# Splitting the value matmuls of causal attention by key halves, around the next scores

## The chip, the cores and the metric

The kernel runs on the 8 cores of one Trainium2 chip, one sequence of the batch on each core. The metric is the device time of the slowest core in microseconds (us).

## The reference

One transformer layer for eight sequences of 2048 tokens, 1024 wide. A modulation vector per sequence gives the scales and shifts `sa, ca, ga, sb, cb, gb`. Then:

```
h = layernorm(x) * (1 + ca) + sa
k, q, v = W_K h, W_Q h, W_V h            (16 heads of 64)
attn = softmax(causal(q k^T) / sqrt(64))
x = x + ga * W_O (attn v)
h = layernorm(x) * (1 + cb) + sb
x = x + gb * (shared_ffn(h) + routed_ffn(h))   (top 1 of 8 experts)
```

What the change touches is `attn v`, the sum over keys of the attention weights times the values.

## The kernel before, in words

Each core works through its sequence in stages: modulation and layer norm, the value projection, attention with the query and key projections inside it, the output projection, the second norm with the router, and the feed-forward part. All engines follow orders written out by hand, tied together by semaphores.

**Steps of attention.** The 16 heads are taken as 8 pairs (`fc`). For each pair there are four blocks of 512 queries (`qc`), and for each block the blocks of 128 keys (`pc`) that the causal mask lets through: 4, 8, 12 and 16 steps, 40 to a head pair, 320 in all (`STEPS`, line 32). In the last four steps of a query block the key block lies on the diagonal, and only 512, 384, 256 and 128 of the queries are computed.

**One step.** `scores` (line 554; matmuls at 565) takes two matmuls, one for each head. The contraction is over the 64 features of a head, so each uses 64 of the 128 rows of the array: head 0 the first half, head 1 the second. They write the two banks of one of two score buffers `S2`. ScalarE exponentiates both heads in one instruction (line 884 for full steps, 887 for the narrower ones) into one of four buffers `PT`. On the diagonal GpSimd (POOL) zeroes the masked part of `PT` (line 1340). `values` (line 572) takes two matmuls of all 128 keys, one for each head (lines 589 and 594), with 64 value columns and 64 columns of ones beside them, so that the sum of the weights comes out as well. They add to the two banks of `z2` through all steps of the query block.

**Order on TensorE.** In round i of the loop behind line 601 stand `scores(i + 2)`, then `values(i - 1)`, and after the value steps listed in `FILL` (line 31) one projection unit:

```
FILL = (3, 7, 11, 17, 23, 29, 35, 39)
scores(i + 2)
values(i - 1)
if (i - 1) % NPAIR in FILL: unit(nu)
```

A unit (line 494, matmuls at 506) is eight matmuls of 128 rows and 512 columns that make 512 tokens of the queries or keys of the next head pair. So the first seven head pairs carry eight units each, 56 in all, four of them at the end of a query block, and the eighth head pair carries none.

**Waits around a step.** Scores of step k wait until the exponential of step k - 2 has freed the score buffer. The values of step k wait for its exponential, on the diagonal for POOL's mask, and in the first step of a query block for VectorE, which copies `z2` out in two halves (`keep_z`, line 1045; `stA` at 1050, then `stB` at 1052): the matmul of head 0 waits for the first copy, that of head 1 for the second. The exponential of step k waits for the scores of step k and for the values of step k - 4. VectorE also copies out each unit (`keep_unit`), scales the results (`scale_z`, for which ScalarE inverts the sums at 872 and 875), and does side work on modulation and output weights (`side_work`, line 1071; for g below 20). SP loads for that side work, and POOL issues the loads of projection weights and some casts from memory to memory, at counts of finished scores.

**After attention.** SP loads the input rows again once all scores are done; the output projection (`project_o`) and the second norm wait for the last values.

Of the kernel before, what the change touches and what calls it, by code (L numbers as in the profile page):

```python
# [19 lines left out]
NB = S // 128  # L20
# [5 lines left out]
VW = 192  # L26
# [5 lines left out]
STEPS = [(fc, qc, pc) for fc in range(FC) for qc in range(NTC)  # L32
         for pc in range(4 * qc + 4)]
# [18 lines left out]
def diag_of(i):  # L52

    return sum(1 for (_f, qc, pc) in STEPS[:i] if pc >= 4 * qc)
# [37 lines left out]
def build_nc():  # L92
# [46 lines left out]
    def at(name, shape, dtype, offset):  # L139
        return nc.alloc_sbuf_tensor_at(name, shape, dtype, offset=offset)  # L140
# [7 lines left out]
    Vb = at("Vb", [128, FC * NB * VW], BF16, R1)  # L148
# [22 lines left out]
    PT = [at(f"PT{i}", [128, 1024], BF16, R6 + 2 * KB * i) for i in range(4)]  # L171
# [65 lines left out]
    with ExitStack() as top:  # L237
        def sem(name):
            return top.enter_context(nc.semaphore(name))
# [3 lines left out]
        z2 = top.enter_context(nc.psum_tensor("z2", [128, 1024], F32))  # L243
# [33 lines left out]

        p_s, a_exp, g_sel, p_pv, v_za, v_zb = (sem(n) for n in (
            "p_s", "a_exp", "g_sel", "p_pv", "v_za", "v_zb"))
        v_sum, a_lz, a_rz, v_zn, v_wo = (sem(n) for n in (  # L280
            "v_sum", "a_lz", "a_rz", "v_zn", "v_wo"))

# [64 lines left out]
        with nc.Block() as blk:  # L347
# [132 lines left out]
            def _(e):  # L480

                e.wait_ge(g_ones, 1)
                for n in range(2 * DC):
                    v, c = n // DC, n % DC
                    e.wait_ge(v_dg, n + 1)
                    for hf in range(2):
# [4 lines left out]
                            start=True, stop=True, skip_group_check=True)  # L491
                    mm.then_inc(p_bc, 1)

                def unit(u):
                    fc, k = u // 8, u % 8
                    tc, kind = k // 2, k % 2
                    if u >= 2:
                        e.wait_ge(v_u, u - 1)
                    if k == 0:
                        e.wait_ge(ld_qk[fc % 2], 16 * (fc // 2 + 1))  # L500
                    if fc == 0 and kind == 0:
                        e.wait_ge(a_T, 4 * tc + 4)
                    o = (u % 2) * 512
                    for dc in range(DC):
                        c = (kind * DC + dc) * 128
                        mm = e.matmul(ut[:, o:o + 512],  # L506
                                      wqk[fc % 2][:, c:c + 128],
                                      Hb[:, dc * S + tc * 512:
                                         dc * S + (tc + 1) * 512],
                                      start=(dc == 0), stop=(dc == DC - 1),  # L510
                                      skip_group_check=True)
                    mm.then_inc(p_u, 1)
# [20 lines left out]
                for t in range(NB):  # L533
# [3 lines left out]
                    o = (t % 2) * 512  # L537
# [16 lines left out]
                def scores(i):  # L554
                    fc, qc, pc = STEPS[i]
                    c = max(0, pc * 128 - qc * 512)
                    if i < 2:
                        e.wait_ge(a_v, NB - 1 + i)
                    else:
                        e.wait_ge(a_exp, i - 1)  # L560
                    if pc == 0:
                        e.wait_ge(v_u, 8 * fc + 2 * qc + 2)
                    for h in range(2):
                        r = slice(64 * h, 64 * h + 64)
                        mm = e.matmul(  # L565
                            S2[i % 2][:, 512 * h + c:512 * h + 512],
                            Kb[fc % 2][r, pc * 128:(pc + 1) * 128],
                            Qb[fc % 2][r, qc * 512 + c:(qc + 1) * 512],
                            start=True, stop=True, skip_group_check=True)
                    mm.then_inc(p_s, 1)  # L570

                def values(i):
                    fc, qc, pc = STEPS[i]
                    g = fc * NTC + qc
                    c = max(0, pc * 128 - qc * 512)
                    last = pc == 4 * qc + 3
                    e.wait_ge(a_exp, i + 1)
                    if pc >= 4 * qc:
                        e.wait_ge(g_sel, diag_of(i) + 1)
                    if pc == 0:  # L580
                        if g == 0:
                            e.wait_ge(a_T, NB)
                            e.wait_ge(g_one, 1)
                        else:
                            e.wait_ge(v_za, g)


                    o = (fc * NB + pc) * VW
                    e.matmul(z2[:, c:512], Vb[:, o:o + 128],  # L589
                             PT[i % 4][:, c:512], start=(pc == 0), stop=last,  # L590
                             skip_group_check=True)
                    if pc == 0 and g:
                        e.wait_ge(v_zb, g)
                    e.matmul(z2[:, 512 + c:1024], Vb[:, o + 64:o + 192],  # L594
                             PT[i % 4][:, 512 + c:1024], start=(pc == 0),
                             stop=last, skip_group_check=True
                             ).then_inc(p_pv, 1)

                scores(0)
                scores(1)  # L600
                nu = 8
                for i in range(NST + 1):
                    if i + 2 < NST:
                        scores(i + 2)
                    if i:
                        values(i - 1)
                        if (i - 1) % NPAIR in FILL and nu < 8 * FC:
                            unit(nu)
                            nu += 1
# [924 lines left out]
```

## Time and profile before

| | us |
|---|---|
| median of 3 runs | 1518.6 (1517.79 to 1520.09) |
| profiled execution, first to last instruction, slowest core | 1517.0 |
| the same over the eight cores | 1497.8 to 1517.0 |
| TensorE busy | 1373.9 |
| ScalarE busy | 539.6 |
| score matmuls (line 565), 640 | 115.7 |
| value matmuls (lines 589 and 594), 640 | 111.0 and 112.2 |
| exponentials (lines 884 and 887), 320 | 212.9 and 54.4 |

All rows are of one profiled execution, on core 4, the slowest. Busy times are sums of single instructions; matmuls are pipelined and their ends are modelled, so the start of one matmul to the start of the next tells more than a busy time. `PE` is TensorE's matmuls, `PEld` its weight loads, `ACT` ScalarE, `DVE` VectorE. `L565` is line 565 of the kernel. `x2` in a row of the timeline means two instructions merged into one entry.

### The profile page before, as it was taken

The page shows a single profiled execution, that of the slowest core. Times are in us where ns is not written, and L with a number is a line of the kernel's source. Part 1 is how long each engine was busy: PE and PEld are TensorE (multiplying, and loading weights), DVE is VectorE, ACT ScalarE, POOL GpSimd, SP SyncE. Part 2 cuts the span into 40 slices and gives each one's busy share as a digit, 9 for nine tenths or more (in the row PEclk, how much of TensorE's full clock was granted, in tenths as well). Part 3 has the DMA queues.
Part 4 walks back from the last instruction along what each step waited for, and adds up shares of the span by engine and source line. Part 5 has one row for each costly group of instructions (what it writes and reads, how often), then busy time and mean ns, then how long its engine had stood idle before and what let it go on. Part 6 is the DMA issues. An engine that isn't in the chain of part 4 may idle for free.

```text
span 1517.0 us, 23741 instructions; the slowest of 8 cores (1497.8 to 1517.0 us)
## 1 busy us (share of the span) xinstructions
PE 1373.9 (91%) x8001; PEld 719.2 (47%) x8080; DVE 585.9 (39%) x974; ACT 539.6 (36%) x799; POOL 389.1 (26%) x540
## 2 busy tenths in 40 slices
PE   3297999999999789689989899999999999999996
PEld 2143333333333234334547548657567576576463
DVE  6455365666533369313222223232232232232222
ACT  0264677878788746310211111202202111111010
POOL 2254121222221236640212121230221121211221
PEclk9998999999999999789999999999999999999998
DMA  8998234343232479798878967977978978789683
GB/s 266 247 142 113 72 91 129 109 128 98 56 60 55 96 200 313 171 153 187 152 147 185 145 163 170 166 165 164 177 175 168 184 171 144 175 172 150 147 290 100
DMA packets 67426, 235.08 MB, mean 155 GB/s; under 512 B 12000, under 2 KB 12016, under 8 KB 66928
## 3 DMA queue, kind: packets, MB, share of 16 engines
q0 software_dynamic: 43088, 155.25, 55.0%
q1 hardware_dynamic: 19616, 65.73, 13.1%
q10 hardware_dynamic: 4608, 12.58, 2.5%
q8 instruction: 70, 1.15, 0.3%
q14 instruction: 44, 0.36, 0.1%
HBM read 327.88 MB, written 46.19 MB: 247 GB/s over the span
## 4 chain that ended last, share of the span: by engine, by line
PE 75%; DMA 12%; ACT 4%; issue 3%; DVE 2%; POOL 1%; another core or an unknown queue 1%; SPq 0%; ACTq 0%; DVEq 0%; POOLq 0%
PE S L698 35%; PE z L745 9%; PE ut L745 8%; PE ut L506 7%; PE S L565 6%; PE z L589 5%; PE z L594 3%; DMA wf<-wmod 3%; DMA xt<-x 3%; ACT PT L884 3%; DMA xw<-x 2%; PE S L524 2%; DMA y<-XR,il_s 1%; DMA ring<-wrt 1%
## 5 line engine op out<-in xcount | busy, mean ns | idle before, releaser
L698 PE MATMUL S<-XgT,ring 128*128 128x384 bf16 x2048 | 337.6, 328 | 6.5 <-DVE act L1225 4.2
L930 ACT ACTIVATE sil<-S 128x384 f32<-128x384 f32 (+2 forms) x240 | 109.3, 455 | 635.5 <-PE S L698 618.5
L1225 DVE TENSOR_TENSOR act<-sil,S 128x384 bf16<-128x384 f32 (+2 forms) x240 | 122.2, 510 | 425.5 <-PE S L698 409.0
L698 PEld LDWEIGHTS S<-XgT,ring 128*128 128x128 bf16 x2048 | 201.3, 98 | 141.1 <-issue 10.8
L698 PE MATMUL S<-Hb,shw 128*128 128x256 bf16 (+1 forms) x1792 | 230.0, 291 | 7.3 <-DVE act L1225 7.2
L884 ACT ACTIVATE PT<-S 128x1024 bf16<-128x1024 f32 x224 | 212.9, 1030 | 42.0 <-PE S L565 41.5
L698 PEld LDWEIGHTS S<-Hb,shw 128*128 128x128 bf16 x1792 | 175.9, 98 | 61.2 <-issue 15.7
L315 POOL DMA_DIRECT2D ring<-wrt x168 | 89.8, 537 | 395.8 <-PE S L698 341.3
L1340 POOL TENSOR_SCALAR_AFFINE_SELECT PT<-PT 128x256 bf16<-128x256 bf16 x128 | 69.6, 552 | 253.7 <-ACT PT L884 202.4
L565 PE MATMUL S<-Qb,Kb 64*128 64x512 bf16 (+3 forms) x640 | 115.7, 355 | 14.2 <-ACT PT L884 11.5
L506 PE MATMUL ut<-Hb,wqk 128*128 128x512 bf16 x489 | 116.6, 379 | 2.3 <-DMA wqk<-wqk 0.9
L594 PE MATMUL z<-PT,Vb 128*128 128x512 bf16 (+1 forms) x320 | 112.2, 351 | 3.0 <-DVE stB L1052 1.6
L589 PE MATMUL z<-PT,Vb 128*128 128x512 bf16 (+3 forms) x310 | 111.0, 358 | 3.4 <-POOL PT L1340 2.5
L565 PEld LDWEIGHTS S<-Qb,Kb 64*128 64x128 bf16 x640 | 34.1, 93 | 143.3 <-issue 143.3
L745 PE MATMUL ut<-ring,act 128*128 128x512 bf16 x375 | 86.5, 384 | 5.1 <-DMA ring<-wrt 4.7
L745 PE MATMUL z<-ring,act 128*128 128x512 bf16 x376 | 85.0, 381 | 1.5 <-DVE act L1225 1.1
L506 PEld LDWEIGHTS ut<-Hb,wqk 128*128 128x128 bf16 x512 | 48.5, 98 | 55.2 <-issue 1.1
L1252 DVE TENSOR_TENSOR XR<-XR,tt 128x512 f32<-128x512 f32 x80 | 51.8, 688 | 37.2 <-DMA XR<-y,il_s 33.6
L887 ACT ACTIVATE PT<-S 128x768 bf16<-128x768 f32 (+2 forms) x96 | 54.4, 602 | 30.0 <-PE S L565 29.2
L524 PE MATMUL S<-wv,Hb 128*128 128x512 bf16 x249 | 62.1, 402 | 1.0 <-issue 0.4
L589 PEld LDWEIGHTS z<-PT,Vb 128*128 128x128 bf16 x320 | 30.6, 96 | 67.7 <-issue 62.1
L745 PEld LDWEIGHTS ut<-ring,act 128*128 128x128 bf16 x384 | 37.5, 98 | 51.7 <-issue 8.0
(111 smaller groups left out, 1298.8 us busy)
## 6 DMA issues: line engine op xcount, KB each, us to landing
ring<-wrt POOLq DMA_DIRECT2D x168, 512.0 KB, 12.3
wm<-wmod SPq DMA_DIRECT2D x32, 512.0 KB, 4.6
wbf<-wrt POOLq DMA_DIRECT2D x24, 512.0 KB, 10.0
shw<-wsh POOLq DMA_DIRECT2D x24, 512.0 KB, 12.6
ring<-wbf POOLq DMA_DIRECT2D x24, 512.0 KB, 6.1
wf<-wmod SPq DMA_DIRECT2D x16, 512.0 KB, 12.2
xt<-x ACTq DMA_DIRECT2D x16, 512.0 KB, 26.0
xw<-x SPq DMA_DIRECT2D x16, 512.0 KB, 6.0
```

What stands on the lines that cost most here:

```text
L315: e.dma_start(ring[n % NRING][:], src).then_inc(ld_ring[n % NRING], 16)
L506: mm = e.matmul(ut[:, o:o + 512], wqk[fc % 2][:, c:c + 128], Hb[:, dc * S + tc * 512: dc * S + (tc + 1) * 512], start=(dc == 0), stop=(dc ...
L524: mm = e.matmul(S2[t % 2][:, hf * 512:(hf + 1) * 512], Hb[:, dc * S + t * 128:dc * S + (t + 1) * 128], wv[:, dc * D + hf * 512: dc * D + ( ...
L565: mm = e.matmul(S2[i % 2][:, 512 * h + c:512 * h + 512], Kb[fc % 2][r, pc * 128:(pc + 1) * 128], Qb[fc % 2][r, qc * 512 + c:(qc + 1) * 512 ...
L589: e.matmul(z2[:, c:512], Vb[:, o:o + 128], PT[i % 4][:, c:512], start=(pc == 0), stop=last, skip_group_check=True)
L594: e.matmul(z2[:, 512 + c:1024], Vb[:, o + 64:o + 192], PT[i % 4][:, 512 + c:1024], start=(pc == 0), stop=last, skip_group_check=True).then ...
L698: mm = e.matmul(out, w[:, m * 1024 + dc * 128: m * 1024 + (dc + 1) * 128], rhs, start=(dc == 0), stop=(dc == DC - 1), skip_group_check=True)
L745: mm = e.matmul(acc[j % 2][:, hf * 512:(hf + 1) * 512], act[:, o:o + 128], w[:, c:c + 512], start=(ic == 0), stop=(ic == IC - 1), skip_gro ...
L884: e.activation(PT[i % 4][:], S2[i % 2][:], AF.Exp).then_inc(a_exp, 1)
L930: e.activation(sil[q % 2][:, 0:n], S2[q % 2][:, 0:n], AF.Silu).then_inc(a_sl, 1)
L1225: e.tensor_mul(act[:, a0 + ic * n:a0 + (ic + 1) * n], sil[q % 2][:, 0:n], S2[q % 2][:, 512:512 + n]).then_inc(v_act, 1)
L1340: e.affine_select(p, p, [[0, 2], [1, 128]], ALU.is_ge, 0.0, base=0, channel_multiplier=-1).then_inc(g_sel, 1)
```

## The change

Each value matmul of 128 keys becomes two of 64 keys: a quarter `(h, r)` is head h with key half r, where r chooses the half of the array's rows. The four quarters of a step are issued as two pairs, and in each pair one quarter uses the first half of the rows and the other the second half, on different banks of `z2`. In odd and even steps the pairs change places, so that the second pair of a step and the first pair of the next use the same halves for the same banks. The first pair of a step now stands ahead of the scores of three steps later, the second pair behind them. Ahead of the second pair TensorE waits on a new semaphore, `p_half`, that the last matmul of the first pair raises. In the first step of a query block both waits for VectorE's copies stand ahead of the first pair. Units stand behind the second pair, after the same steps as before.

```diff
+        p_half = sem("p_half")
...
-                    e.matmul(z2[:, c:512], Vb[:, o:o + 128],
-                             PT[i % 4][:, c:512], start=(pc == 0), stop=last,
-                             skip_group_check=True)
                     if pc == 0 and g:
                         e.wait_ge(v_zb, g)
-                    e.matmul(z2[:, 512 + c:1024], Vb[:, o + 64:o + 192],
-                             PT[i % 4][:, 512 + c:1024], start=(pc == 0),
-                             stop=last, skip_group_check=True
-                             ).then_inc(p_pv, 1)
+                    if i % 2:
+                        quarter(i, c, 1, 0)
+                        quarter(i, c, 0, 1).then_inc(p_half, 1)
+                    else:
+                        quarter(i, c, 0, 0)
+                        quarter(i, c, 1, 1).then_inc(p_half, 1)
+
+                def quarter(i, c, h, r):
+
+                    fc, qc, pc = STEPS[i]
+                    o = (fc * NB + pc) * VW + 64 * h
+                    k = slice(64 * r, 64 * r + 64)
+                    first = (i % 2) ^ h ^ r == 0
+                    return e.matmul(
+                        z2[:, 512 * h + c:512 * h + 512],
+                        Vb[k, o:o + 128],
+                        PT[i % 4][k, 512 * h + c:512 * h + 512],
+                        start=(pc == 0 and first),
+                        stop=(pc == 4 * qc + 3 and not first),
+                        skip_group_check=True)
+
+                def other_quarters(i):
+
+                    fc, qc, pc = STEPS[i]
+                    c = max(0, pc * 128 - qc * 512)
+                    e.wait_ge(p_half, i + 1)
+                    if i % 2:
+                        quarter(i, c, 0, 0)
+                        quarter(i, c, 1, 1).then_inc(p_pv, 1)
+                    else:
+                        quarter(i, c, 1, 0)
+                        quarter(i, c, 0, 1).then_inc(p_pv, 1)
...
                 for i in range(NST + 1):
+                    if i:
+                        values(i - 1)
                     if i + 2 < NST:
                         scores(i + 2)
                     if i:
-                        values(i - 1)
+                        other_quarters(i - 1)
```

## Rows read from the trace of the kernel before

**Rows 1.** The head of the page.

```profile
span 1517.0 us, 23741 instructions; the slowest of 8 cores (1497.8 to 1517.0 us)
```

**Rows 2.** Table of stretches: length, busy us and instructions by engine, clock, DMA share, GB/s.

```profile
core 4: us, PE busy (x) PEld busy (x) DVE busy (x) ACT busy (x) POOL busy (x), PEclk, DMA share, GB/s
353.60:400.10 46.50, 45.05 (x222) 14.79 (x226) 29.22 (x40) 37.36 (x50) 10.32 (x17) 1.00 0.28 80
511.00:525.00 14.00, 11.58 (x49) 2.89 (x50) 3.81 (x7) 11.78 (x15) 2.56 (x5) 0.88 0.22 39
```

**Rows 3.** Timeline of TensorE in the fifth period: start, length, engine, line, what.

```profile
367.60 0.39 PE L565 MATMUL S<-Qb,Kb 64*128 64x512 bf16 x2 [0.25 <-ACT PT L884]
...
369.87 0.39 PE L565 MATMUL S<-Qb,Kb 64*128 64x512 bf16 x2
370.19 0.39 PE L589 MATMUL z<-PT,Vb 128*128 128x512 bf16 x1
370.42 0.38 PE L594 MATMUL z<-PT,Vb 128*128 128x512 bf16 x1
370.73 0.39 PE L565 MATMUL S<-Qb,Kb 64*128 64x512 bf16 x2
...
374.33 0.39 PE L565 MATMUL S<-Qb,Kb 64*128 64x512 bf16 x2
...
376.92 0.34 PE L565 MATMUL S<-Qb,Kb 64*128 64x384 bf16 x2
...
379.18 0.39 PE L565 MATMUL S<-Qb,Kb 64*128 64x512 bf16 x2
```

**Rows 4.** Timeline of weight loads in one unit.

```profile
367.99 1.45 PEld L506 LDWEIGHTS ut<-Hb,wqk 128*128 128x128 bf16 x8
```

**Rows 5.** Chain of waits in the same period: start, us, what.

```profile
366.43 1.03 ACT PT L884
367.46 0.14 issue
...
375.26 1.73 PE ut L506 x8
```

**Rows 6.** Timeline of ScalarE in the same period, with the idle time ahead.

```profile
366.43 2.86 ACT L884 ACTIVATE PT<-S 128x1024 bf16<-128x1024 f32 x3 [0.48 <-PE S L565]
370.41 5.61 ACT L884 ACTIVATE PT<-S 128x1024 bf16<-128x1024 f32 x6 [1.13 <-PE S L565]
```

**Rows 7.** Timeline of TensorE and POOL where the eighth head pair begins.

```profile
498.32 0.45 PE L589 MATMUL z<-PT,Vb 128*128 128x512 bf16 x1 [2.18 <-POOL PT L1340]
```

**Rows 8.** Timeline around ends of query blocks: mask, copies and scores.

```profile
196.24 0.67 DVE L1052 COPY stB<-z 128x512 f32<-128x512 f32 x1
...
196.89 0.39 PE L565 MATMUL S<-Qb,Kb 64*128 64x512 bf16 x2
...
368.99 0.68 DVE L1052 COPY stB<-z 128x512 f32<-128x512 f32 x1
...
379.53 1.38 POOL L1340 TENSOR_SCALAR_AFFINE_SELECT PT<-PT 128x256 bf16<-128x256 bf16 x1
...
380.89 0.39 PE L565 MATMUL S<-Qb,Kb 64*128 64x512 bf16 x2 [0.25 <-ACT PT L884]
...
382.51 0.68 DVE L1052 COPY stB<-z 128x512 f32<-128x512 f32 x1
383.16 0.39 PE L565 MATMUL S<-Qb,Kb 64*128 64x512 bf16 x2
```

**Rows 9.** Timeline at two changes of query block in the eighth head pair.

```profile
503.08 0.68 DVE L1052 COPY stB<-z 128x512 f32<-128x512 f32 x1
...
504.40 1.00 ACT L884 ACTIVATE PT<-S 128x1024 bf16<-128x1024 f32 x1
...
525.07 0.68 DVE L1052 COPY stB<-z 128x512 f32<-128x512 f32 x1
...
526.75 1.94 ACT L884 ACTIVATE PT<-S 128x1024 bf16<-128x1024 f32 x2 [0.47 <-PE S L565]
```

**Rows 10.** Chain of waits behind the end of attention.

```profile
548.60 11.74 DMA y<-xw
560.47 7.60 DMA xw<-x
```

More of the change, by code:

```diff
@@ L575, in values @@
                     c = max(0, pc * 128 - qc * 512)
-                    last = pc == 4 * qc + 3
                     e.wait_ge(a_exp, i + 1)
@@ L585, in values @@
                             e.wait_ge(v_za, g)
-                    o = (fc * NB + pc) * VW
-                    e.matmul(z2[:, c:512], Vb[:, o:o + 128],
-                             PT[i % 4][:, c:512], start=(pc == 0), stop=last,
-                             skip_group_check=True)
                     if pc == 0 and g:
                         e.wait_ge(v_zb, g)
-                    e.matmul(z2[:, 512 + c:1024], Vb[:, o + 64:o + 192],
-                             PT[i % 4][:, 512 + c:1024], start=(pc == 0),
-                             stop=last, skip_group_check=True
-                             ).then_inc(p_pv, 1)
+                    if i % 2:
[26 more added lines that the diff above has]
+                        quarter(i, c, 0, 1).then_inc(p_pv, 1)
                 scores(0)
```

## The prediction

> **What bounds the kernel now.** I read the page first: 1517.0 us from first to last instruction on the slowest core [rows 1]. The median run, 1518.6 us, is 1.6 us more, which I take as what lies around the span; the sum below is a difference on the span and is added to the median. Second the table of stretches: a period of attention (one head pair with eight projection units, 353.6 to 400.1) takes 46.5 us, with TensorE busy 45.05, ScalarE 37.36, clock 1.00, that is 2.4 GHz [rows 2]. TensorE looks like the bound, but its ends are modelled, so third I read TensorE start by start [rows 3]. Two score matmuls of 64 rows run side by side. A unit's eight matmuls stream for 1.73 us [rows 5], so 512 columns take 0.216, 128 columns 0.054. From scores to first value matmul it is 0.32, from the second value matmul to the next scores 0.31, between the two value matmuls about 0.22: each change between 64-row and 128-row matmuls costs about 0.10 beyond the stream. A full step is 0.86 when nothing holds it (369.87 to 370.73).
>
> Fourth, the chain of waits and ScalarE's timeline, which show that this 0.86 rarely counts. Six exponentials run from 370.41 to 376.02, each 1.03 long [rows 5], so one starts every (5.61 - 1.03) / 5 = 0.92 [rows 6]. Scores of step k+3 wait for exponential k+1, since two score buffers exist; after its end comes 0.14 of waking [rows 5]. So the period is a repeated chain: first scores after a unit, 0.54 to their exponential (369.87 to 370.41), exponentials at 0.92, the last scores before the next unit (released 0.14 after an exponential), value matmuls, unit, next scores. TensorE's spare time lies under the exponentials; ScalarE's idle time, 1.13 us before 370.41 [rows 6], lies under the unit.
>
> **The change, part by part.**
>
> *Changes of form removed.* Two per step go in 320 steps; the 56 units keep two each (second value pair to unit, unit to first value pair). That frees 640 - 112 = 528 changes of 0.10, some 53 us of TensorE. What counts is how much of it is on the chain.
>
> *The new wait.* The second pair waits for the first pair's end: a matmul of 512 columns lasts 0.39 [rows 3], waking is taken as the 0.14 above, so the second pair starts 0.53 after the first. The scores in the middle cover 2 x 0.216 = 0.43 of it. Behind that wait on TensorE stand the second pair, the next step's first pair and, after it, the next scores. The trace of before has no wait of TensorE on itself: below, 0.43 (no cost); above, 0.53. I take 0.53. A full step becomes 0.53 + 0.22 = 0.75 against 0.86.
>
> *Weight loads.* Four per step replace two of the values'. In a unit eight loads lie under seven streams [rows 4], so a load of the same form can be hidden; no row shows a 64-row pair directly behind another. Below, nothing exposed; above, the 0.10 of a change of form for each pair. I take nothing, as the unit's rows are the nearest in which the form stays.
>
> The Trainium skill, TensorE: Matmul & The Clock Gate, Part 3, speaks against this: loads overlap a running matmul only in another row group. The unit's loads, all of 128 rows, overlap regardless [rows 4]. By the rows the sum is 1527; what the rule would make of it is the second rival.
>
> *Unit in the middle of a query block* (after pairs 7, 17, 29, 35). Before, last scores to next scores: 0.216 + 0.10 + 0.43 + 0.10 + 1.73 = 2.58; the rows have 374.33 to 376.92, 2.59. After: scores 0.216, second pair 0.216, change 0.10, unit 1.73, change 0.10, first pair of the next step 0.216 = 2.58. Equal: the unit is moved past half a value step, no more. The 0.11 per step saved beside it goes into waiting for exponentials at 0.92. If that cover were gone, some 20 full steps a period would give 2 us.
>
> *Unit at the end of a query block* (after pairs 3, 11, 23, 39). The value step before it is 128 columns wide, the one after it 512. Before: 0.216 + 0.10 + 2 x 0.054 + 0.10 + 1.73 = 2.25 (367.60 to 369.87, 2.27). After: 0.216 + 0.054 + 0.10 + 1.73 + 0.10 + 0.216 = 2.42. A loss of 0.16, and ScalarE idles there, so it passes on. There are 28; the one between the seventh and eighth head pairs is covered by a 2.18 us wait for POOL [rows 7]. 27 x 0.16 = **4.4 us**.
>
> *Narrow steps.* Where TensorE itself is the chain, as 376.92 to 379.18, three steps take 2.26, 0.75 each [rows 3]. After, the new wait sets 0.75. No gain.
>
> *Waits now ahead of scores.* Before, scores k+3 stood ahead of value step k and its waits; now the first pair, with its waits for the exponential, for POOL's mask and for both of VectorE's copies, stands ahead of them. (a) POOL's mask of pair 23 ends 379.53 + 1.38 = 380.91 beside VectorE's side work [rows 8]; with 0.14 and 0.054, scores start at 381.10 rather than 380.89: 0.21 in the five periods that have such side work (g below 20), **1.0 us**. (b) After a block's last values the copies end 0.20 before the next scores (368.99 + 0.68 against 369.87) [rows 3, 8], just enough for 0.14; in the third block the margin is gone (382.51 + 0.68 = 383.19 against 383.16): 0.17 in five periods, first at 196.91 against 196.89, last this one: **0.8 us**. (c) The eighth head pair has no units, and scores were what filled the copies. First block change: copies end 503.76, first pair 503.90, scores 504.12, exponential 504.66 for 504.40 [rows 9]: 0.26. Third: copies end 525.75, first pair 525.89, scores 526.11, exponential 526.65, the one behind it 526.65 + 0.92 = 527.57 for 526.75: 0.82; the second I take as the third. Sum **1.9 us**. (d) The last steps have no scores in the middle: pair 39 ends about 0.3 later, **0.3 us**.
>
> No DMA issue moves on any queue. SP's loads and POOL's casts hang on the count of scores, which is late by the same; attention's end is followed by stores and loads on the chain [rows 10], so a late end moves all behind it.
>
> Sum: 4.4 + 1.0 + 0.8 + 1.9 + 0.3 = 8.4 us; 1518.6 + 8.4 = **1527.0 us**, 0.55% slower (1525.4 on the span). Only 0.2%, 3 us, can be told from no change. Without (a) to (d) it is 1523; with (c) twice over, as the last head pair already has stretches at 1.2 GHz (mean clock 0.88 over 511 to 525 [rows 2]), 1529. Own range, with 2 us for what else was costed at nothing: 1521 to 1531.
>
> **Rivals.**
> 1. *Nothing that counts.* The 0.16 is absorbed and the gains and losses under the exponentials cancel: 1516 to 1521, say 1519. For it: most steps are paced by ScalarE. Against: ScalarE is idle after units, 1.13 in one place, so a late first score is not absorbed. 0.13.
> 2. *Loads of a following pair in sight.* 0.10 for each pair behind a pair: three times 0.316 = 0.95 a full step, above ScalarE's 0.92. Each unit's chain gets 0.2 (56 x 0.2 = 11 us), some 15 ScalarE-paced steps in eight periods 0.03 each (4 us), some five narrow steps in eight 0.1 each (4 us): 1527 + 19 = 1546; with half of it exposed 1536. For it: the 0.10 exists at each change of form. Against: no load is in sight in a unit. 0.17.
> 3. *Changes around units become free* (the other side: not slower). The place is the edge of each unit: if the unit's first load runs under the second value pair, and the next pair's under the unit, 0.2 leaves each of 56 chains, 11.2 us, and 1527.0 - 11.2 = 1515.8. It decides from the point where these edges cost less than 0.05 each, when the loss of 8.4 begins to be outweighed. For it: the pairs' loads are halves. Against: a unit's end to scores of 64 rows, and scores to values, cost the full 0.10 now [rows 3]. 0.13.
> 4. *The change does not do what it says*: quarters of a pair run one after the other. Two more streams of 0.216 in each unit's chain, 24 us, and a full step of 1.08, some 36 us: 1587. Score pairs start together [rows 3], and the quarters have their shape. 0.02.
>
> **Numbers.** Forecast 0.55, rivals 0.13, 0.17, 0.13, 0.02. Faster by over 0.2% (below 1515.6): most of rival 3, 0.08. Within 0.2%: rival 1 and the rest of rival 3, 0.18. Slower: 0.74. The range is 1516 to 1541: it holds the forecast, rival 1, part of rival 3 and rival 2 up to half exposure and a little over; about 0.2 is outside.
>
> **What would show it.** Right: a period of about 47.2 us for 46.5; scores, values and scores without a gap beyond the stream; second pairs 0.53 behind first pairs in steps nothing else holds; exponentials still 0.92 apart; 2.42 for 2.27 across block ends, 2.58 across the other units; TensorE later than the copies at block changes of the last head pair. Wrong: a period below 46.5 (edges of units under 0.05: rival 3), a gap of 0.1 between pairs (rival 2), quarters 0.2 apart (rival 4), or a second pair much later than 0.53.

## The result and the profile after

The changed kernel takes 1539.5 us (median of 4 runs, 1538.1 to 1540.6), the kernel before 1518.2 (4 runs, 1516.8 to 1520.1): a ratio of 1.0127, with a 95% interval of 1.0105 to 1.0149. The medians differ by 21 us, and the ratio makes it 19 us (16 to 23 by the interval), where 8.4 had been forecast. The sign is the forecast one and the time lies in the stated range, but the loss is more than twice as large. Each ratio below is to runs of the kernel before beside that experiment (medians of 1522 to 1528 us, so bare times of different experiments do not compare), and runs in which a die ran slower at a lower clock are left out.

The page of the changed kernel, with its head, its busy times and the group of the quarter matmuls:

```profile
span 1536.5 us, 25420 instructions; the slowest of 8 cores (1512.6 to 1536.5 us)
...
PE 1375.6 (90%) x8720; PEld 757.1 (49%) x8720; DVE 585.9 (38%) x974; ACT 540.3 (35%) x799; POOL 393.3 (26%) x540
...
L603 PE MATMUL z<-PT,Vb 64*128 64x512 bf16 (+3 forms) x1280 | 196.9, 350 | 18.9 <-POOL PT L1366 9.2
```

TensorE is busy as long as before, while its value matmuls idle 18.9 us, half of it on POOL's masks. The table of stretches, for one period of the changed kernel on core 1, answers to [rows 2]:

```profile
core 1: us, PE busy (x) PEld busy (x) DVE busy (x) ACT busy (x) POOL busy (x), PEclk, DMA share, GB/s
360.00:408.70 48.70, 44.85 (x304) 19.56 (x304) 29.15 (x40) 37.42 (x49) 11.37 (x18) 1.00 0.25 70
```

A period takes 48.7 us instead of 46.5, with the same work on every engine and the same clock, 1.00 (2.4 GHz). So the loss of this period is waiting. TensorE's timeline of the same period shows where, beside [rows 3]:

```profile
375.74 0.39 PE L566 MATMUL S<-Qb,Kb 64*128 64x512 bf16 x2 [0.32 <-ACT PT L910]
375.96 0.23 PE L603 MATMUL z<-PT,Vb 64*128 64x128 bf16 x2
376.12 1.90 PE L507 MATMUL ut<-Hb,wqk 128*128 128x512 bf16 x8
377.96 0.39 PE L603 MATMUL z<-PT,Vb 64*128 64x512 bf16 x2
378.18 0.38 PE L566 MATMUL S<-Qb,Kb 64*128 64x512 bf16 x2
378.50 0.61 PE L603 MATMUL z<-PT,Vb 64*128 64x512 bf16 x4
378.93 0.39 PE L566 MATMUL S<-Qb,Kb 64*128 64x512 bf16 x2
379.26 0.61 PE L603 MATMUL z<-PT,Vb 64*128 64x512 bf16 x4
379.89 0.39 PE L566 MATMUL S<-Qb,Kb 64*128 64x512 bf16 x2
...
382.63 0.39 PE L566 MATMUL S<-Qb,Kb 64*128 64x512 bf16 x2
382.85 0.39 PE L603 MATMUL z<-PT,Vb 64*128 64x512 bf16 x2
383.18 1.90 PE L507 MATMUL ut<-Hb,wqk 128*128 128x512 bf16 x8
...
385.24 0.33 PE L566 MATMUL S<-Qb,Kb 64*128 64x384 bf16 x2
...
387.73 0.34 PE L603 MATMUL z<-PT,Vb 64*128 64x384 bf16 x2 [0.26 <-POOL PT L1366]
...
389.07 0.29 PE L603 MATMUL z<-PT,Vb 64*128 64x256 bf16 x2 [0.51 <-POOL PT L1366]
...
390.42 0.23 PE L603 MATMUL z<-PT,Vb 64*128 64x128 bf16 x2 [0.62 <-POOL PT L1366]
```

Read it from the top. The change does what it says: a first pair (377.96), scores 0.22 later, the second pair 0.54 after the first (378.50), and in the same entry (x4, 0.61 = 0.39 + 0.22) the next step's first pair directly behind it, with no gap for loads. A step that nothing holds takes 0.75 (378.18 to 378.93). Across the unit in the middle of the block the scores stand 2.61 apart (382.63 to 385.24), as before. Across the unit at the block's end they stand 2.44 apart (375.74 to 378.18), where [rows 3] have 2.27. The last three rows are new: three first pairs in line wait for POOL, 1.39 us together, with the scores behind them.

What POOL, VectorE and ScalarE do meanwhile, in their timelines of the same kernel and core:

```profile
384.45 0.41 POOL L1366 TENSOR_SCALAR_AFFINE_SELECT PT<-PT 128x256 bf16<-128x256 bf16 x1 [9.79 <-ACT PT L910]
386.66 3.61 POOL L1366 TENSOR_SCALAR_AFFINE_SELECT PT<-PT 128x256 bf16<-128x256 bf16 x3 [1.80 <-ACT PT L913]
...
386.63 0.69 DVE L1094 TENSOR_TENSOR zfl<-stB,rec 64x512 bf16<-64x512 f32 x1
387.35 2.65 DVE L1107 TENSOR_TENSOR wo_s<-wm,gx_bc 128x1024 bf16<-128x1024 f32 x2
...
378.72 5.61 ACT L910 ACTIVATE PT<-S 128x1024 bf16<-128x1024 f32 x6 [1.29 <-PE S L566]
...
388.51 1.02 ACT L910 ACTIVATE PT<-S 128x1024 bf16<-128x1024 f32 x1 [0.98 <-PE S L566]
389.74 1.02 ACT L910 ACTIVATE PT<-S 128x1024 bf16<-128x1024 f32 x1 [0.21 <-PE S L566]
391.09 1.02 ACT L910 ACTIVATE PT<-S 128x1024 bf16<-128x1024 f32 x1 [0.32 <-PE z L603]
```

A mask takes 0.41 us alone and 1.2 (3.61 / 3) beside VectorE's side work. The same three masks of the kernel before, on its core 4, are this row of POOL's timeline:

```profile
378.35 2.56 POOL L1340 TENSOR_SCALAR_AFFINE_SELECT PT<-PT 128x256 bf16<-128x256 bf16 x3 [1.80 <-ACT PT L887]
```

They were stretched there too, but scores stood ahead of them, and TensorE was held up by none. Now the next block's scores come late, and ScalarE idles ahead of three exponentials. Where the six exponentials of a row run unhindered (378.72), they take the same 5.61 us as in [rows 6].

At each block change of the last head pair, which has no units, the first pair waits out both copies (TensorE and ScalarE, core 1):

```profile
516.60 0.39 PE L603 MATMUL z<-PT,Vb 64*128 64x512 bf16 x2 [1.61 <-DVE stB L1078]
516.81 0.39 PE L566 MATMUL S<-Qb,Kb 64*128 64x512 bf16 x2
...
525.80 0.39 PE L603 MATMUL z<-PT,Vb 64*128 64x512 bf16 x2 [1.61 <-DVE stB L1078]
...
526.56 3.77 ACT L910 ACTIVATE PT<-S 128x1024 bf16<-128x1024 f32 x4 [1.17 <-PE S L566]
```

POOL's masks hold up first pairs there too, where the eighth head pair begins and once ahead of the third block change (same core):

```profile
511.10 0.61 PE L603 MATMUL z<-PT,Vb 64*128 64x512 bf16 x2 [2.45 <-POOL PT L1366]
...
535.30 0.34 PE L603 MATMUL z<-PT,Vb 64*128 64x384 bf16 x2 [0.54 <-POOL PT L1366]
```

The granted clock of this stretch is not the same everywhere. These are the last head pair, from its fifth scores to the last, in the table of stretches: core 7 of the kernel before, then cores 7 and 6 of the changed kernel.

```profile
498.50:535.10 36.60, 30.62 (x143) 8.22 (x142) 11.81 (x20) 33.88 (x43) 6.21 (x14) 0.95 0.41 73
508.70:547.50 38.80, 28.35 (x214) 13.30 (x212) 11.82 (x20) 34.02 (x43) 6.38 (x14) 0.96 0.37 63
510.20:552.70 42.50, 33.08 (x214) 13.91 (x212) 11.81 (x20) 35.01 (x43) 6.46 (x14) 0.76 0.37 62
```

At about the same clock the stretch grows by 2.2 us; a core granted 0.76, a mean of 2.4 and 1.2 GHz, takes 3.7 us more.

**The account.** From the events that the score matmuls raise, less their stream and a constant, each core gives the start of every scores. "Attention" below is the time from the first to the last scores, a mean over the 8 cores of the profiled execution. It grows from 370.4 to 387.1 us, by 16.7; what follows it takes 974.8 and 974.9. (The starts in the timeline itself give 370.1 and 386.9; the account lies 0.2 to 0.3 above them in every row, which leaves the differences as they are.) A "stretch" is the time between the scores behind two units (7 to 11 runs from behind the unit after step 7 to behind the one after step 11); the table has the median over the cores in a typical one of the periods with side work. The last column but one is the last head pair, from its fifth scores to the last, a mean over cores; it moves with the granted clock as well, and so does the attention.

| kernel | 39 to 3 | 7 to 11 | 11 to 17 | 17 to 23 | last pair | attention |
|---|---|---|---|---|---|---|
| before | 4.70 | 4.68 | 7.05 | 6.24 | 37.3 | 370.4 |
| after | 4.95 | 4.93 | 7.05 | 7.68 | 40.1 | 387.1 |
| order_alone | 4.83 | 4.83 | 7.05 | 7.66 | 42.4 | 388.3 |
| split_alone | 5.21 | 5.18 | 7.78 | 7.15 | 43.8 | 412.9 |
| after_side | 4.97 | 4.93 | 7.05 | 6.73 | 40.7 | 382.2 |
| before_side | 4.74 | 4.68 | 7.05 | 6.24 | 37.4 | 369.6 |
| after_fewer_waits | 4.85 | 4.85 | 7.05 | 7.64 | 39.2 | 385.4 |
| after_turn | 5.03 | 4.72 | 7.32 | 7.45 | 39.9 | 388.9 |
| after_u64 | 5.02 | 4.77 | 6.83 | 7.03 | 39.9 | 376.9 |
| all64 | 5.6 | 4.18 | 7.07 | 7.0 | 39.2 | 377.5 |
| after_last_z | 4.94 | 4.93 | 7.05 | 7.67 | 36.0 | 383.2 |
| u64_side_waits | 4.90 | 4.69 | 6.83 | 6.60 | 40.5 | 372.2 |
| u64_all | 4.72 | 4.69 | 6.83 | 6.60 | 35.8 | 365.8 |

Of the three stretches not shown, 3 to 7, 23 to 29 and 29 to 35 change by 0.02 at most after the change, and 35 to 39, with a block end, goes from 4.60 to 4.87. A stretch with a block end therefore grows by 0.25 to 0.27, the third block with side work by 1.44, one with a unit in mid-block by nothing.

### The profile page after: what moved, and what is told of

Read it like the earlier page. It is cut to its first block, busy times and chain, and to the rows that moved or that the text cites. A ratio compares the mean times of both kernels' runs of the same rounds, so it can differ in the third digit from the quotient of the medians.

```text
span 1536.5 us, 25420 instructions; the slowest of 8 cores (1512.6 to 1536.5 us)
## 1 busy us (share of the span) xinstructions
PE 1375.6 (90%) x8720; PEld 757.1 (49%) x8720; DVE 585.9 (38%) x974; ACT 540.3 (35%) x799; POOL 393.3 (26%) x540
## 4 chain that ended last, share of the span: by engine, by line
PE 72%; DMA 10%; ACT 6%; issue 5%; DVE 3%; POOL 2%; another core or an unknown queue 1%; SPq 0%; ACTq 0%; DVEq 0%; POOLq 0%
PE S L724 34%; PE z L771 9%; PE ut L771 8%; PE ut L507 7%; PE z L603 6%; PE S L566 4%; ACT PT L910 4%; PE S L525 3%; DMA wf<-wmod 3%; DMA xw<-x 2%; DMA y<-XR,il_s 2%; DMA ring<-wrt 1%; DMA wqk<-wqk 1%; DVE xw L1155 1%
## 5 line engine op out<-in xcount | busy, mean ns | idle before, releaser
L603 PE MATMUL z<-PT,Vb 64*128 64x512 bf16 (+3 forms) x1280 | 196.9, 350 | 18.9 <-POOL PT L1366 9.2
L1366 POOL TENSOR_SCALAR_AFFINE_SELECT PT<-PT 128x256 bf16<-128x256 bf16 x128 | 73.8, 587 | 264.0 <-ACT PT L910 211.1
L603 PEld LDWEIGHTS z<-PT,Vb 64*128 64x128 bf16 x1280 | 78.5, 93 | 109.5 <-issue 94.9
L507 PE MATMUL ut<-Hb,wqk 128*128 128x512 bf16 x512 | 122.2, 383 | 1.1 <-DMA wqk<-wqk 1.1
L566 PEld LDWEIGHTS S<-Qb,Kb 64*128 64x128 bf16 x640 | 38.7, 94 | 75.3 <-issue 71.6
L1270 DVE TENSOR_TENSOR tt<-ut,gx_bc 128x512 f32<-128x512 f32 x40 | 25.8, 686 | 101.2 <-PE ut L771 101.1
```

The costliest lines, as they stand in the source:

```text
L507: mm = e.matmul(ut[:, o:o + 512], wqk[fc % 2][:, c:c + 128], Hb[:, dc * S + tc * 512: dc * S + (tc + 1) * 512], start=(dc == 0), stop=(dc ...
L566: mm = e.matmul(S2[i % 2][:, 512 * h + c:512 * h + 512], Kb[fc % 2][r, pc * 128:(pc + 1) * 128], Qb[fc % 2][r, qc * 512 + c:(qc + 1) * 512 ...
L603: return e.matmul(z2[:, 512 * h + c:512 * h + 512], Vb[k, o:o + 128], PT[i % 4][k, 512 * h + c:512 * h + 512], start=(pc == 0 and first), ...
L1366: e.affine_select(p, p, [[0, 2], [1, 128]], ALU.is_ge, 0.0, base=0, channel_multiplier=-1).then_inc(g_sel, 1)
```

## The experiments

**The order without the split.** Whole matmuls of 128 keys, head 0 ahead of the scores and head 1 behind, with no wait between.

```diff
-                    if i % 2:
-                        quarter(i, c, 1, 0)
-                        quarter(i, c, 0, 1).then_inc(p_half, 1)
...
+                    e.matmul(z2[:, c:512], Vb[:, o:o + 128],
+                             PT[i % 4][:, c:512], start=(pc == 0), stop=last,
+                             skip_group_check=True)
...
+                    e.matmul(z2[:, 512 + c:1024], Vb[:, o + 64:o + 192],
+                             PT[i % 4][:, 512 + c:1024], start=(pc == 0),
+                             stop=last, skip_group_check=True
+                             ).then_inc(p_pv, 1)
...
-                        other_quarters(i - 1)
+                        other_values(i - 1)
```

> The order of the change without the split: whole value matmuls of 128 rows, the one of head 0 ahead of the scores, the one of head 1 behind them, both copies waited for ahead of the first. Theory A (the loss is what now stands ahead of the scores: half a value step at block ends, POOL's masks beside side work, the copies of the last head pair): the loss stays without the split. Block-end chain 0.216 + 0.10 + 0.054 + 1.73 + 0.216 + 0.10 = 2.42 for 2.27, the stretch from unit 17 to unit 23 about 7.7 us for 6.24 in the first five periods, full steps 0.86: 1533 to 1542. Theory B (the loss is the split: quarters, four loads, the wait of TensorE on itself): 1516 to 1523, stretch 17 to 23 at 6.3.

Measured: ratio 1.0099 (1.007 to 1.0127), attention 388.3. The loss comes with the order. On top of it the split changes attention by -1.2 us: -2.3 in the last head pair, which has no units (42.4 to 40.1), and +1.1 ahead of it.

**The split without the order.** Scores, first pair, wait, second pair: the call of `values` stands behind `scores` again.

```diff
-                    if i:
-                        values(i - 1)
                     if i + 2 < NST:
                         scores(i + 2)
                     if i:
+                        values(i - 1)
                         other_quarters(i - 1)
```

> The split without the order: scores, first pair, wait, second pair. Masks stand behind scores again, but nothing covers the 0.53 between the pairs. Theory A: stretch 17 to 23 loses the masks' share, but each unit's chain gets 0.53 - 0.22 = 0.32 and narrow steps about 0.3 each; the stretch 11 to 17 goes from 7.05 to 7.4, a period to 49.5 to 51: 1540 to 1555. Theory B: as the changed kernel or a little more, 1539 to 1545, with the stretch 17 to 23 still at 7.7 or above.

Its profiled execution took 1574.4 us, attention 412.9; no interval was measured. TensorE's timeline on core 1:

```profile
376.20 0.39 PE L566 MATMUL S<-Qb,Kb 64*128 64x512 bf16 x2
376.43 0.38 PE L603 MATMUL z<-PT,Vb 64*128 64x512 bf16 x2
376.96 0.39 PE L603 MATMUL z<-PT,Vb 64*128 64x512 bf16 x2 [0.15 <-PE z L603]
377.18 0.39 PE L566 MATMUL S<-Qb,Kb 64*128 64x512 bf16 x2
```

The wait of 0.53 now stands bare (376.43 to 376.96). A step takes 0.98 here, more than the 0.92 of an exponential, so TensorE paces all of attention and the stretch 11 to 17 grows to 7.78, more than was expected (7.4). The stretch 17 to 23, on the other hand, is below the 7.68 of the changed kernel, which fits with masks whose waits stand behind the scores again.

**VectorE's side work out of the masks' way.** In the third block it stands behind the copies of that block instead of ahead of them: in the changed kernel, and as a control in the kernel before.

```diff
-                    side_work(g + 2)
                     if more:
                         keep_unit(u + 5)
...
+                    side_work(g + 2)
```

> The changed kernel with VectorE's side work of the third query block moved behind the copies of that block, away from the masks of pairs 20 to 23. Theory A: the masks go back to 0.41 each, the stretch 17 to 23 falls from 7.7 to 6.8 in the first five periods, as in the sixth, which has no side work: 5 to 7 us less, 1531 to 1535. Theory B: nothing, 1538 to 1541.

> The kernel before with the same side work moved. There the masks' waits stand behind scores, so the stretch 17 to 23 stays at 6.24: both theories 1516 to 1520; over 2 us faster would say that the masks cost the kernel before too.

In the changed kernel attention falls by 4.9 us to 382.2, all of it in the stretch 17 to 23 (7.68 to 6.73); the ratio is 1.0105 (1.007 to 1.0141). In the kernel before nothing moves: 1.0014 (0.9997 to 1.0032), attention 369.6. POOL and TensorE of the edited changed kernel, core 1:

```profile
383.82 1.65 POOL L1367 TENSOR_SCALAR_AFFINE_SELECT PT<-PT 128x256 bf16<-128x256 bf16 x3 [1.80 <-ACT PT L913]
...
384.90 0.34 PE L603 MATMUL z<-PT,Vb 64*128 64x384 bf16 x2 [0.26 <-POOL PT L1367]
...
386.84 0.39 PE L566 MATMUL S<-Qb,Kb 64*128 64x512 bf16 x2 [0.24 <-ACT PT L910]
```

Three masks take 1.65 instead of 3.61, and of three waits one is left, 0.26, its mask being beside VectorE's scaling of the previous result. The masks are slow because of VectorE's work, and they cost time because the change put their waits ahead of scores. (The last head pair reads 40.7 for 40.1; the edit does not touch it.)

**Fewer satisfied waits.** On the diagonal POOL's mask already implies the exponential, so that wait is dropped there.

```diff
-                    e.wait_ge(a_exp, i + 1)
                     if pc >= 4 * qc:
                         e.wait_ge(g_sel, diag_of(i) + 1)
+                    else:
+                        e.wait_ge(a_exp, i + 1)
```

> The changed kernel without the wait for the exponential on diagonal steps, where POOL's mask, which is waited for as well, already comes behind it. Theory C (behind the self-wait TensorE's queue has nothing issued ahead, so each further wait shows, about 0.1 a piece, between a narrow first pair and the scores): the stretches behind block ends, 39 to 3, 7 to 11 and 35 to 39, fall by about 0.1 each, from 4.95, 4.93 and 4.87 to 4.85, 4.83 and 4.77, a period by 0.2 to 0.4. If satisfied waits cost nothing there: no stretch changes by over 0.03.

One run: 1538.7 us, attention 385.4. The two stretches with a block end and no side work fall by 0.10 and 0.08 (4.95 to 4.85, 4.93 to 4.85), 35 to 39 from 4.87 to about 4.8. Three of the dropped waits stand in each such stretch, so one that is already satisfied costs somewhere between 0.03 and 0.1 there; which of the three counts was not tried.

**Scores first at a block's first step.** There the scores stand ahead of the first pair and its copies, as before the change.

```diff
+                    late = i > 1 and STEPS[i - 1][2] == 0
+                    if late and i + 2 < NST:
+                        scores(i + 2)
                     if i:
                         values(i - 1)
-                    if i + 2 < NST:
+                    if not late and i + 2 < NST:
                         scores(i + 2)
```

> The changed kernel with scores ahead of the first pair in the first step of a query block alone. Theory A: the scores behind a block end are no longer late by half a value step nor by the copies, but the pair behind them has 0.32 of its wait uncovered, so the scores one step later are late instead: a period stays within 0.4 of 48.7. In the last head pair, without units, scores fill the copies again: the time from its fifth scores to the last falls from 40.1 to about 38.

A miss: the last head pair stays at 39.9, and attention rises to 388.9 (1547.3 us for the profiled execution). TensorE's timeline at a block's start:

```profile
375.83 0.39 PE L566 MATMUL S<-Qb,Kb 64*128 64x512 bf16 x2
376.06 0.38 PE L603 MATMUL z<-PT,Vb 64*128 64x512 bf16 x2
376.59 0.61 PE L603 MATMUL z<-PT,Vb 64*128 64x512 bf16 x4 [0.15 <-PE z L603]
```

Nothing covers the second pair's wait then: 0.53 bare. What it gives at the copies it takes back, so it settles nothing about them.

**Units in pairs of 64 rows.** No change of form is left in attention: two units run together as sixteen pairs, each pair with one matmul of either, and eight pairs stand where a unit stood.

```diff
+                def unit_pair(m):
...
+                    for r in range(2):
+                        kind = r ^ r8
+                        k = slice(64 * r, 64 * r + 64)
+                        mm = e.matmul(ut[:, kind * 512:kind * 512 + 512],
+                                      wqk[fc % 2][k, c:c + 128],
+                                      Hb[k, dc * S + tc * 512:
+                                         dc * S + (tc + 1) * 512],
...
-                            unit(nu)
+                            fill(8)
```

> The changed kernel with the units split as well: eight pairs of 64 rows for two units at a time in each place of a unit, so that no change of form is left in attention. Theory A: 0.10 leaves either edge of each unit, mid-block chain 2.58 to 2.38; the stretches 11 to 17 and 23 to 29 fall from 7.05 to 6.85, a period by 1.6, attention by 11 us: 1526 to 1531. If changes of form cost nothing there: no stretch changes.

Ratio 1.0031 (1.0002 to 1.0059), attention 376.9, 10.2 less than in the changed kernel. TensorE's timeline, core 1, across a unit in mid-block:

```profile
369.94 0.39 PE L566 MATMUL S<-Qb,Kb 64*128 64x512 bf16 x2
...
370.38 1.91 PE L638 MATMUL ut<-Hb,wqk 64*128 64x512 bf16 x16
372.10 0.40 PE L603 MATMUL z<-PT,Vb 64*128 64x512 bf16 x2
372.32 0.34 PE L566 MATMUL S<-Qb,Kb 64*128 64x384 bf16 x2
```

Eight pairs stream in 1.72 (370.38 to 372.10), as eight whole matmuls do, and the scores stand 2.38 apart for 2.61: each edge of a unit costs 0.1 in the changed kernel, and it is on the chain. These edges are no part of the loss, for in mid-block the kernel before has them too (2.59); taking them away is a gain of its own.

**Units spread over the steps.** Two versions place those pairs between steps and at block ends (five, four and two at a block end, the rest one by one), with scores first at block ends; the second also loads weights earlier and moves more pairs.

```diff
+TURN = (5, 4, 2)
+MIDS = (*range(5, 10), *range(13, 18), *range(25, 30), *range(33, 38))
...
+                        if v % NPAIR in MIDS:
+                            fill(1)
```

> A version worked out from the theory: units in 64-row pairs, spread out. Scores stand ahead of the first pair at block ends, with five pairs of a unit ahead of them, four behind and two between first and second pair; one pair stands in the wait of 20 other steps; side work lies away from the masks. If the loss is what stands ahead of scores and long units under which ScalarE idles, a period comes to 42 to 44 us, between ScalarE's 37.4 busy and the 46.5 of before, and the kernel to 1490 to 1505. If the split itself is what costs: 1535 or more.

> The spread version with its own three stalls mended: the load of projection weights issued 32 steps earlier (its first units waited 0.7 for it), VectorE's scaling behind the copies of a block, and two scores instead of one ahead of the second pair at a block end, with unit pairs also ahead of scores where ScalarE inverts sums. Theory A (ScalarE idles under whatever stands ahead of scores): ScalarE's idle time at block ends falls from 1.7 to about 0.6, a period from 46.7 to 42 to 43.5, attention from 377 to about 350: 1490 to 1502. If TensorE's own work is the limit of the period instead: no change, 46 to 47.

Both miss. The first measures 1.004 (0.9994 to 1.0085), attention 377.5: what 7 to 11 gains (4.18), 39 to 3 loses (5.6). The second measures 1.0537 (1.0517 to 1.0557). Its waits of TensorE (sum, times, longest) and its table of stretches, core 0:

```profile
PE ut L642 <- DVE Kb L1092: 36.4, 25, 1.7
PE z L607 <- DVE stB L1128: 35.5, 23, 4.4
```

```profile
350.00:400.00 50.00, 36.92 (x312) 17.58 (x308) 27.18 (x49) 31.07 (x39) 6.27 (x13) 0.97 0.38 101
400.00:450.00 50.00, 40.01 (x304) 17.93 (x298) 20.55 (x28) 31.72 (x41) 8.44 (x17) 0.87 0.25 64
```

TensorE stands for VectorE's copies of units and results, although VectorE is busy for only 27 of 50 us: two orders written out by hand no longer fit together. In the second stretch the granted clock is also at 0.87, a mean of 2.4 and 1.2 GHz. Which of VectorE's entries holds up the others was not followed.

**The last head pair without its copies' wait.** Its blocks use the units' accumulator and their own by turns.

```diff
+        def z_of(g):
+            return ut if g in (NG - 4, NG - 2) else z2
...
+                        elif g == NG - 4:
+                            e.wait_ge(v_u, 8 * FC)
+                        elif g > NG - 4:
+                            e.wait_ge(v_zb, g - 1)
```

> The changed kernel in which the last head pair, which has no units, accumulates its four query blocks by turns in the two accumulators (that of the units and the usual one), so that no first pair waits for the copies of the block just ended; nothing else differs. Theory A (the last head pair is slower than before because scores stand behind the copies' waits at its block changes): its time from the fifth scores to the last, 40.1 us after the change and 37.3 before, falls by at least the 1.9 that the copies were priced at, to 38.2 or less, and below 37.3 if the same copies also held the kernel before up. Theory B (it is the narrow steps and the waits that are already satisfied, each some 0.1): 39.5 or more. Attention 387.1 to about 385.2 by A, 386.5 or more by B; the whole 1536 to 1538 by A, 1539 by B.

Ratio 1.0078 (1.0043 to 1.0113). The last head pair falls from 40.1 to 36.0, attention by 3.9 to 383.2. On the cores at a mean clock of 0.95 to 0.96 it falls from 38.8 and 39.0 to between 35.5 and 35.9, so about 3.2 of the 4.1 is left at an equal clock. TensorE's timeline at the second block change, core 1, where the changed kernel waits 1.61:

```profile
526.26 0.23 PE L607 MATMUL z<-PT,Vb 64*128 64x128 bf16 x2
526.49 0.39 PE L607 MATMUL ut<-PT,Vb 64*128 64x512 bf16 x2
```

The next block's first pair follows in 0.23. The time falls below that of the kernel before (37.3 on the mean, 36.6 at a clock of 0.95), so the copies cost something there too.

**All edits together.** The kernel with units in pairs, with the side work moved and fewer waits; then with two accumulators in the last head pair as well. The edits are those above.

> The kernel with units of 64-row pairs (attention 376.9 us), with VectorE's side work of the third block behind that block's copies and without the exponential's wait on diagonal steps. If the three causes are separate terms, the stretch 17 to 23 falls from 7.03 to about 6.7 in the periods with side work (1.5 us in five) and the satisfied waits give 1.7 us as they did alone: attention about 373.5 us, ratio to the kernel before 1.001 (1.0031 less 3.4 in 1523). If they share one cause, nothing more comes of it: 376 to 377, ratio 1.003.

> The same with the last head pair's blocks by turns in two accumulators as well. If the terms add, attention is another 2 to 3 us shorter, about 371 us, within 1 us of the 370.4 of the kernel before, and the ratio is 0.998 to 1.001: everything that the change costs is then accounted for by named terms, and what it was to gain (53 us of TensorE in changes of form) is not on the path. If the order costs something else, attention stays at 374 or more.

The first: 1.002 (0.9982 to 1.0058), attention 372.2. The second: 0.9975 (0.9936 to 1.0014), attention 365.8. The terms add, and come to 5 us more than expected (371 us). This is the shortest attention of all, 4.6 us below the kernel before, but the whole cannot be told from it. It does not prove the account of the loss by itself, since the units in pairs also take away edges that the kernel before pays. In the changed kernel the other three edits, one by one, gave 4.9, 1.7 and 3.9 back, 10.5 of the 16.7; the half value step that stands ahead of the scores at each block end was read from the timeline and not taken away.

## Why the prediction was right or wrong

**What bounds the kernel: right.** The 53 us of TensorE that the removed changes of form free, by the prediction's count, are not on the chain. In mid-block scores start 0.91 apart (379.89 to 382.63, three steps in 2.74), where a step that nothing holds takes 0.75: exponentials pace them, and 11 to 17, 23 to 29 and 29 to 35 are unchanged to 0.02.

**The new wait: right.** Priced at 0.53, measured 0.54, covered by the scores in its middle; with it uncovered, attention is 42.5 us longer than in the kernel before (split_alone).

**Weight loads: right.** Pairs follow pairs at 0.22. The row of weight loads of the changed kernel in the step at 379.26 shows why:

```profile
379.23 0.25 PEld L603 LDWEIGHTS z<-PT,Vb 64*128 64x128 bf16 x4 [0.34 <-issue]
```

Four loads lie in 0.25, while the pair that starts at 379.26 already streams, in the same two halves of the rows. So the rule in the Trainium skill, TensorE: Matmul & The Clock Gate, Part 3, that loads overlap only in another row group, is not borne out here, and rival 2 falls.

**Units in mid-block: right**, 0.00 to 0.02 for 0.

**Units at block ends: right.** 2.42 was forecast for 2.27, and the scores stand 2.44 apart (375.74 to 378.18).

**Narrow steps: put at nothing, and they cost.** The stretches with a block end grow by 0.25 to 0.27, 0.09 more than the unit's 0.16. That 0.09 lies in the three steps ahead of the unit (2.50 for 2.41). It comes with the split, for in order_alone they take 2.36. Dropping one wait on each diagonal step gave 0.08 to 0.10 back: the prediction counted streams and changes of form, and no price for passing a wait when nothing has been issued ahead. Both together make some 6.1 us in six periods. The seventh grows by 1.15, most of it at its end: the prediction held the loss there to be covered by the 2.18 us wait for POOL, but the scores behind that unit, which stood ahead of that wait before, now stand behind it (511.10).

**(a) POOL's mask beside the side work: the step that failed.** The prediction moved the one mask that stood nearest, that of pair 23, and took its end from the trace of before: 0.21 and, with the copies in (b), 0.38 a period. Instead three masks in line wait, 0.26, 0.51 and 0.62, for each late first pair now delays the scores behind it. The stretch grows by 1.44, of which some 0.25 is the unit: 1.2 in each of five periods, 6.0 us for the forecast 1.9. Moving the side work gave 4.9 of it back and left the kernel before as it was. The mask of the last head pair (0.54, at 535.30), where there is no side work, was put at nothing too. That masks slow down beside VectorE is also what the Trainium skill has (GPSIMD Engine Reference, 8. Key points: GpSimd shares its memory interfaces with VectorE and contends with its instructions of two inputs); the trace agrees, 1.2 against 0.41.

**(b), the copies of the third block: too large.** 0.17 was forecast beside the unit's 0.16. Across the unit at that block's end the scores stand 2.47 to 2.51 apart in four of the five periods with side work (3.12 in one), and 2.43 with the side work moved away: in the four, 0.04 to 0.08.

**(c), the copies of the last head pair: right mechanism, and the size near once the clock is equal.** 1.9 was forecast, 2.8 measured on the mean, 2.2 to 2.4 on cores at a clock of 0.95 to 0.96. Behind the first, second and third block change the scores are late by 0.3, 0.7 and 1.8 more, for 0.26, 0.82 and 0.82. At the third, four cores at full clock take 6.03 from the 24th to the 29th scores, where all eight took 5.00, with the mask's 0.54 among it; the other four were granted less there (0.58 to 0.74) and take 6.61 to 7.48. Why the clock fell on some cores and not on others was not followed.

**(d), the end: too small, and not seen in the whole.** From the last scores to the first matmul of the output projection it takes 2.65 to 2.86 instead of 1.78, 0.9 or more for 0.3; but all that follows the last scores takes 974.9 for 974.8.

**Sum.** 6.1 and 1.15 for block ends, 6.0 for the third block, 2.8 for the last head pair (some 0.5 of it lower clock), 0.2 in the sixth period: 16.3 of the 16.7 us by which attention grew on the mean of the cores. The slowest core of the profiled executions grew by 19.5, the medians by 21. The 3 to 5 us between are not accounted for: the spans of the cores lie up to 24 us apart (1512.6 to 1536.5), no experiment was made on that, and it stays open.

**Rivals.** The third rival's price was right and its premise false: edges of units do cost 0.1 each after the change, and taking them away gave 10.2 us of attention for the 11.2 it had worked out. Rivals 1 and 4 fall with the rows above.

## What to carry to other kernels

Time freed on an engine counts only where that engine is the last to be waited for: here an estimated 53 us of TensorE (528 changes of 0.10) lay under exponentials. When a step is moved ahead of another in a queue, all its waits move with it, and then every instruction in line must be priced with its own delay fed into the next, not the nearest one with the others held where they were. A wait of an engine on itself is cheap only as long as independent work of its length stands in the middle.

## What the runs showed of the hardware that was not expected

A half-row pair of matmuls can run directly behind another pair in the same rows, at 0.215 us a pair (eight pairs in 1.72), with no load in sight. Three waits that are already satisfied cost TensorE 0.08 to 0.10 us together in a stretch where little has been issued ahead (one run). A mask of 128 x 256 took POOL 0.41 us alone; three took 1.65 with one of VectorE's products of two operands beside the first of them, and 3.61 with such products beside all. In the last head pair the granted clock was 0.91 to 1.00 over the cores before and 0.76 to 0.96 after.
